# When a tile's result is added into the output: two tiles later in six pieces, or one tile later in two bursts

## The chip, the cores and the metric

The kernel runs on one core of a Trainium2 chip. A core has five engines, each with its own in-order stream of instructions: TensorE (PE, matrix multiply, results go to PSUM banks), VectorE (DVE), ScalarE (ACT), GpSimd (POOL) and SyncE (SP, which issues most DMAs). They meet only through semaphores. The metric is the device time of one execution in microseconds: 732.8 us before the change (median of 3 runs, 730.84 to 734.85).

## The reference

Inputs are x (4 x 256 tokens of 128 numbers), a context of the same shape, a mask, gates and weights. Four blocks follow one another, each with a residual:

```
x = x + tanh(gx0) * mlstm(layernorm(x), ctx, ctx)
x = x + tanh(gf0) * switch_head_attention(layernorm(x))     # 8 heads, 5 experts, top 3
x = x + tanh(gx1) * perceiver_attention(ctx, layernorm(x))  # 16 heads of 64
x = x + tanh(gf1) * moe(layernorm(x))
```

Only the last one is touched by the change. It is a mixture of 8 experts in which every token goes to one:

```
p = softmax(x @ gate_w);  expert = argmax(p);  w = p[expert]
h = gelu(x @ w1[expert] + b1[expert])      # 128 -> 512
y = h @ w2[expert] + b2[expert]            # 512 -> 128
out = w * y
```

## The kernel before, in words

Everything is resident in SBUF. A number that needs more than fp16 is kept as two fp16 halves, high and low, so one exact product is three matmuls (high x high, high x low, low x high).

The last block ("stage d", `pe_d`, `act_d`, `pool_d`, `dve_d`) works on slot tiles. The 8 token tiles of 128 are routed in two groups: `ROUTED` puts token tiles 0 to 5 in group 0 and 6 and 7 in group 1. Tokens of a group are sorted by expert into slots, each expert padded to whole tiles, so group 0 has at most 13 slot tiles and group 1 at most 9: `TILES` = (13, 9), `ALL` = 22. Which expert a slot tile belongs to is only known at run time; it is read from the tile `texp` into registers (`load_experts`, L1515, whose loads are L1521), on PE (address of the weights) and on ACT (address of the bias). `dispatch` (L1500) gathers the tokens of up to 4 slot tiles by matmuls with a one-hot matrix, 512 columns wide.

Slot tile n then goes through these steps, each an instruction or a group of them:

1. `hidden(n)` on PE, L1525: 4 slices f of the hidden layer, 3 matmuls each, into `bank_h[n % 2]`.
2. `gelu(n)` on ACT, L1629: 4 activations into `hf`.
3. `pool_d` on POOL, L1665: the high half `hTh`. `hidden_low(n)` on DVE, L1739: the low half `hTl`.
4. `outputs(n)` on PE, L1545: 2 matmuls for the bias b2 (L1553, L1554), 4 x 3 for the product, into `bank_y[n % 2]`.
5. `y_high(n)` on ACT, L1641: the high half `yh`. `y_low(n)` on DVE, L1743: the low half `yl`.
6. `combine(n)` on PE, L1569: for every token tile of the group (6 or 2) two matmuls (L1579, L1580) that put the rows of y back at their tokens with a one-hot matrix `ohT` (`back_rows(n)` on DVE, L1734) and add them up in PSUM.

`add_out(g)` (L1752) multiplies the sum of a group by the router's weight and adds it to x; SP stores it. The router's weights come from `weigh_exp` on ACT (an Exp, which needs a table load after the Gelus) and `expert_weights` on DVE.

The order of the work is written out by hand. In turn n of the loop PE issues `hidden(n + 2)` and `outputs(n)`. Between the slices of both, `combine_piece` puts the combine of tile n - 2 in six pieces: one token tile (2 matmuls) after each of the slices 0 to 2 of either for group 0, one after slice 0 of either for group 1. The tiles `yh` and `yl` are rings of 3 (`YRING`). ACT in turn n issues `gelu(n + 2)` and then `y_high(n)`; DVE issues `hidden_low(n)`, `y_low(n - 1)`, `back_rows(n + 1)`. Some turns have more: PE reads group 1's experts after turn 8 and gathers group 1's tokens after turns 4 to 6; DVE computes group 1's places in turn 2 (`places`) and its one-hot matrices in turn 4. A wait holds up everything behind it on its engine.

Of the kernel before, what the change touches and what calls it, by code (L numbers as in the profile page):

```python
# [5 lines left out]
ALU = mybir.AluOpType  # L6
ACT = mybir.ActivationFunctionType
AX = mybir.AxisListType
F32 = mybir.dt.float32
F16 = mybir.dt.float16  # L10
# [4 lines left out]
P = 128  # L15
# [38 lines left out]
SLOT_CHUNK = 512  # L54
SLOT_CHUNKS = [(g, at, min(SLOT_CHUNK, SLOTS[g] - at)) for g in range(2) for at in range(0, SLOTS[g], SLOT_CHUNK)]
SLOT_TILES = [(g, j) for g in range(2) for j in range(TILES[g])]
HRING, ORING, YRING = 3, 4, 3


def settle(eng, sem):  # L60
# [55 lines left out]
def build(nc, x, ctx_in, mask, g_x, g_f, w_i, b_i, w_f, b_f, ln_w, Wq0, Wkv0, Ws, Wd, Wo0,  # L116
          gm, bm, gl, bl, Wq1, Wk1, Wv1, Wo1, gate_w, w1, b1, w2, b2, out):
    with ExitStack() as stack:
# [168 lines left out]
        m.te = sb("te", [P, N_TILES])  # L287
        m.texp = sb("texp", [P, N_TILES], mybir.dt.int32)
        m.sel8 = sb("sel8", [P, N_TILES], F16)
        m.yh = sb("yh", [P, YRING, D], F16)  # L290
        m.yl = sb("yl", [P, YRING, D], F16)

        s.x_in = sem("x_in")
        s.ctx_in = sem("ctx_in")
# [875 lines left out]
        def act_c(act):  # L1170
            act.wait_ge(s.maskb_ready, 1)
            act.wait_ge(s.v2_ones, 1)

            def high_norm(bank, tiles, done):
                w = (tiles[1] - tiles[0]) * P
                act.activation(m.xdT[:, slice(*tiles), :].rearrange("p t c -> p (t c)"), bank[:, 0:w], ACT.Copy).then_inc(done, 1)

            def high(it, place, j):
                n, kind = job_no[place], j[0]
                if kind == "lat":  # L1180
                    latent_high(act, j[1])
                if kind in ("ao", "lat"):
                    return
                act.wait_ge(s.c_pj_ready, it * PJ + (n + 1))
                bank = bank_pj2[n % 2]
                if kind == "norm":
                    high_norm(bank, NORM_TILES[j[1]], s.c_pj_hi)
                    return
                if kind == "v":
                    dst, src = m.v2h[:, j[2], j[3] * 8:j[3] * 8 + 8, 0:DH2], heads2(bank[:, :])  # L1190
                elif kind == "k":
                    dst, src = m.k2h[:, j[2] % 2, :], bank[:, :]
                else:
                    dst, src = m.q2h[:, j[2] % 4:j[2] % 4 + 2, :].rearrange("p n c -> p (n c)"), bank[:, :]
                act.activation(dst, src, ACT.Copy).then_inc(s.c_pj_hi, 1)

            def exps(it, p, r, between=None):

                act.wait_ge(s.c_S_ready, it * PAIRS + (2 * p + r // 2 + 1))
                if p >= 1:  # L1200
                    act.wait_ge(s.c_P_lo, it * EXPS + (3 * (p - 1) + r + 1))
                if r == 0 and p % HP2 == 0:
                    act.wait_ge(s.maskbias_ready, it + (p // HP2 + 1))
                if r < 2:
                    src, bias = banks[:, 2:4, r * S:(r + 1) * S], m.maskbias[:, r:r + 1]
                    hi, full = (a.rearrange("p (h c) -> p h c", h=2) for a in (m.Ph[:, p % 2, r, :], m.Pf[:, r, :]))
                else:
                    src, bias = banks[:, 4:6, :].rearrange("p h (k c) -> p h k c", k=2), 0.0
                    hi, full = (a.rearrange("p k (h c) -> p h k c", h=2) for a in (m.Ph[:, p % 2, 2:4, :], m.Pf[:, 2:4, :]))
                act.activation(full, src, ACT.Exp, scale=DH2 ** -0.5, bias=bias)  # L1210
                if between:
                    between()
                act.activation(hi, src, ACT.Exp, scale=DH2 ** -0.5, bias=bias).then_inc(s.c_exp_done, 1)  # L1213

            def step(it, t):
                jobs = c_jobs(t)
                exps(it, t, 0, (lambda: high(it, (t, "c"), jobs["c"])) if "c" in jobs else None)
                exps(it, t, 1)
                if "f" in jobs and jobs["f"][0] == "k":
                    high(it, (t, "f"), jobs["f"])  # L1220
                exps(it, t, 2)
                if t % HP2 == HP2 - 1 and t + 1 < STEPS_C:
                    act.wait_ge(s.c_exp_done, it * EXPS + (3 * t + 2))
                    settle(act, s.settled_act)
                    take_bias(it + (t // HP2 + 1))
                for place in "fh":
                    if place in jobs and jobs[place][0] != "k":
                        high(it, (t, place), jobs[place])

            def take_bias(b):  # L1230
                act.activation(m.maskbias[:, :], m.maskcol[:, b, :], ACT.Copy).then_inc(s.maskbias_ready, 1)

            take_bias(0)

            for p, j in enumerate(BEFORE):
                high(0, (-1, p), j)
            for t in range(SPLIT_AT):
                step(0, t)
            for it in range(B - 1):
                for t in range(SPLIT_AT, SPLIT_AT + HP2):  # L1240
                    step(it, t)
            for t in range(STEPS_C - HP2 + SPLIT_AT, STEPS_C):
                step(0, t)

            weigh_exp(act, 0)
            act.wait_ge(s.const, 2)
            act.activation(m.warm[:, :], m.zero16[:, 0:1], ACT.Gelu)
            for k in range(2):
                row_copy(act, k)
            slots_high(act, 0)  # L1250
            slots_high(act, 1)
            experts = load_experts(act, mybir.EngineType.Activation, 0)
            act.wait_ge(s.xd_new, 1)
            high_norm(bk[4], NEW_TILES, s.xd_copied)
            slots_high(act, 2)
            slots_high(act, 3)
            return experts

        def dve_c(dve, ch, stats):
            dve.wait_ge(s.maskb_ready, 1)  # L1260
# [281 lines left out]
                if between:  # L1542
                    between(f)

        def outputs(pe, n, e, between=None):  # L1545
            pe.wait_ge(s.h_lo, n + 1)
            if n >= 2:
                pe.wait_ge(s.y_lo, n - 1)
# [6 lines left out]
            for f in range(FT):  # L1555
# [1 line left out]
                pe.matmul(o, hh, m.w2h[:, e, f, :], start=False, stop=False)  # L1557
                pe.matmul(o, hh, m.w2l[:, e, f, :], start=False, stop=False)  # L1558
                ins = pe.matmul(o, hl, m.w2h[:, e, f, :], start=False, stop=(f == FT - 1))  # L1559
                if f == FT - 1:  # L1560
                    ins.then_inc(s.y_ready, 1)
                if between:
                    between(f)

        def sum_bank(g, t):

            return (bk[6 + t // 4] if g == 0 else bk[4])[:, t % 4 * P:t % 4 * P + D]

        def combine(pe, n, tiles=None):  # L1569

            g, j = SLOT_TILES[n]
            lo, hi = ROUTED[g]
            tiles = range(hi - lo) if tiles is None else tiles
            for t in tiles:
                if t == 0:
                    pe.wait_ge(s.ohT_ready, n + 1)
                    pe.wait_ge(s.y_lo, n + 1)
                to = m.ohT[:, n % ORING, t * P:(t + 1) * P]
                pe.matmul(sum_bank(g, t), to, m.yh[:, n % YRING, :], start=(j == 0 and t % 4 == 0), stop=False, skip_group_check=True)  # L1579
                ins = pe.matmul(sum_bank(g, t), to, m.yl[:, n % YRING, :], start=False, stop=(j == TILES[g] - 1), skip_group_check=True)  # L1580
                if t == hi - lo - 1:
                    ins.then_inc(s.comb_done, 1)

        def combine_piece(pe, n, k):

            if n >= 0:
                lo, hi = ROUTED[SLOT_TILES[n][0]]
                combine(pe, n, [t for t in range(hi - lo) if t * 6 // (hi - lo) == k])

        RANKS_AT, ROWS_AT, DISPATCH_AT, NUMBERS_AT, LOAD = 0, 2, 4, 8, 4  # L1590

        def pe_d(pe, turn, experts):
            for n in range(2):
                hidden(pe, n, experts[n])
            for n in range(ALL):
                if n + 2 < ALL:
                    hidden(pe, n + 2, experts[n + 2], lambda f: combine_piece(pe, n - 2, f) if f < 3 else None)
                elif n >= 2:
                    for k in range(3):
                        combine_piece(pe, n - 2, k)  # L1600
                outputs(pe, n, experts[n], lambda f: combine_piece(pe, n - 2, 3 + f) if f < 3 else None)
                if n == NUMBERS_AT:
                    experts += load_experts(pe, mybir.EngineType.PE, 1)
                if n == RANKS_AT:
# [3 lines left out]
                for c in range(FIRST_CHUNK[1], len(SLOT_CHUNKS)):  # L1608
                    if n == DISPATCH_AT + c - FIRST_CHUNK[1]:
                        dispatch(pe, c)  # L1610
            combine(pe, ALL - 2)
            combine(pe, ALL - 1)

        def weigh_exp(act, g):
# [21 lines left out]

        def y_high(act, n):
            act.wait_ge(s.y_ready, n + 1)
            if n >= YRING:
                act.wait_ge(s.comb_done, n - YRING + 1)  # L1640
            act.activation(m.yh[:, n % YRING, :], bank_y[n % 2][:, 0:D], ACT.Copy).then_inc(s.y_hi, 1)  # L1641

        def act_d(act, experts):
            gelu(act, 0, experts[0])
            gelu(act, 1, experts[1])
            for n in range(ALL):
# [93 lines left out]

        def y_low(dve, n):
            dve.wait_ge(s.y_hi, n + 1)
            dve.tensor_tensor(m.yl[:, n % YRING, :], bank_y[n % 2][:, 0:D], m.yh[:, n % YRING, :], ALU.subtract).then_inc(s.y_lo, 1)  # L1743

        def expert_weights(dve, ch, g):
            t = slice(*ROUTED[g])
# [13 lines left out]
        def dve_d(dve, ch):  # L1760
            back_rows(dve, 0)
            for n in range(ALL):
# [14 lines left out]
                            one_hot(dve, c + 2)  # L1777
                if n == WEIGHTS_AT:
                    expert_weights(dve, ch, 0)
                if n == TILES[0] + 2:  # L1780
                    add_out(dve, 0)
                if n == ALL - 2:
                    expert_weights(dve, ch, 1)
            y_low(dve, ALL - 1)
            add_out(dve, 1)


# [44 lines left out]
        def _(act):  # L1832
# [74 lines left out]
            after_x1(B - 1)  # L1907
            gate_exp(B - 1)
            act_b(act)
            experts = act_c(act)  # L1910
            act_d(act, experts)


        @block.gpsimd
# [424 lines left out]
```

## Time and profile before

| | us |
|---|---|
| median of 3 runs | 732.8 (730.84 to 734.85) |
| the profiled execution | 730.84 |
| its span in the trace | 729.1 |
| stage d in the trace, first matmul of `hidden(0)` to the end | 663.5 to 729.1 |
| PE busy, share of the span | 565.8, 78% |
| DVE busy | 538.5, 74% |
| ACT busy | 312.3, 43% |
| POOL busy | 382.3, 52% |

All times in the trace are microseconds from the start of the span; the execution is 1.7 us longer than it. A matmul is shown with the time until its result is out, so consecutive ones overlap, and it is their starts that tell the rate. "Idle before" is the time for which the engine had nothing running, with what released it.

### The profile page before, as it was taken

What the parts mean: (1) busy time and instruction counts of PE and PEld (TensorE: products, weight loads), DVE (VectorE), ACT (ScalarE), POOL (GpSimd) and SP (SyncE); (2) the same over time, 40 slices, a digit from 0 to 9 for tenths busy, and PEclk for the clock granted to TensorE, in tenths of its full rate; (3) what the DMA queues carried; (4) which work ended last, traced back from release to release, by engine and by line L of the source; (5) the groups of instructions that cost most, each with busy time, mean ns of one, the idle gap of its engine ahead of it and who ended that gap; (6) DMA issues with size and microseconds to landing.
All of it is one profiled execution on the core that took longest, in us unless ns stands there. A gap on an engine that the chain in (4) does not pass through costs nothing. (4 is left out here: it accounts for less than half of the span.)

```text
span 729.1 us, 15105 instructions
## 1 busy us (share of the span) xinstructions
PE 565.8 (78%) x5579; PEld 380.3 (52%) x5579; DVE 538.5 (74%) x1045; ACT 312.3 (43%) x613; POOL 382.3 (52%) x325
## 2 busy tenths in 40 slices
PE   5399756698648837964714788999999999878897
PEld 5277622254335414433512355667667667666795
DVE  4836899849986995998696667776776776667653
ACT  2433200132123113212401557886887887534554
POOL 5523444606562762658967255666786666642221
PEclk9999987959959977995755789999999999999998
DMA  6311000000000000000411000000000000000000
GB/s 188 104 37 30 30 30 0 0 1 1 1 0 1 0 0 0 0 0 0 144 58 30 0 2 2 2 2 2 2 3 2 2 2 2 2 1 2 2 6 27
DMA packets 14171, 13.07 MB, mean 18 GB/s; under 512 B 3120, under 2 KB 11936, under 8 KB 14112
## 3 DMA queue, kind: packets, MB, share of 16 engines
q1 hardware_dynamic: 14112, 12.25, 5.8%
q8 instruction: 41, 0.67, 0.4%
q14 instruction: 18, 0.15, 0.1%
HBM read 11.72 MB, written 0.52 MB: 17 GB/s over the span
## 5 line engine op out<-in xcount | busy, mean ns | idle before, releaser
L1406 POOL TENSOR_TENSOR attn<-work,attn 128x512 f16<-128x512 f32 (+1 forms) x96 | 142.0, 1481 | 89.7 <-ACT attn L1213 89.5
L756 DVE TENSOR_TENSOR work<-banks,gatev 128x512 f32<-128x512 f32 x120 | 79.0, 681 | 14.6 <-PE banks L506 14.2
L1306 DVE TENSOR_REDUCE nmax<-banks 128x2 bf16<-128x1024 f32 x64 | 77.8, 1216 | 3.0 <-PE banks L1058 1.9
L504 PE MATMUL banks<-weights,xbTh 128*128 128x512 f16 x120 | 49.2, 410 | 29.8 <-DVE work L756 28.0
L884 POOL TENSOR_TENSOR work<-work 128x512 f32<-128x512 f32 x24 | 30.7, 1280 | 63.0 <-DVE work L756 60.8
L1210 ACT ACTIVATE work<-banks,maskbias 128x512 f32<-128x512 f32 x64 | 44.2, 691 | 42.0 <-PE banks L1084 42.0
L1994 PE MATMUL banks<-ident,work 128*128 128x128 f32 x276 | 51.5, 323 | 9.7 <-DVE work L2194 3.0
L529 PE MATMUL banks<-attn 64*128 64x256 f16 x64 | 20.7, 338 | 47.9 <-ACT work L670 38.8
L670 ACT ACTIVATE work<-banks,nm 128x256 f32<-128x256 f32 x64 | 26.7, 473 | 62.4 <-DVE nm L781 62.4
L1102 PE MATMUL banks<-work,attn 128*128 128x65 f16 x512 | 52.0, 196 | 1.6 <-POOL attn L1406 1.0
L1102 PEld LDWEIGHTS banks<-work,attn 128*128 128x128 f16 x512 | 48.3, 100 | 8.1 <-POOL attn L1406 4.5
L1103 PE MATMUL banks<-work,attn 128*128 128x65 f16 x512 | 52.1, 196 | 0.0
L1104 PE MATMUL banks<-work,attn 128*128 128x65 f16 x512 | 51.9, 196 | 0.0
L1103 PEld LDWEIGHTS banks<-work,attn 128*128 128x128 f16 x512 | 48.1, 99 | 1.9 <-issue 0.3
L506 PE MATMUL banks<-weights,xbTl 128*128 128x512 f16 x120 | 48.8, 407 | 0.0
L505 PE MATMUL banks<-weights,xbTh 128*128 128x512 f16 x120 | 48.6, 405 | 0.0
L1104 PEld LDWEIGHTS banks<-work,attn 128*128 128x128 f16 x512 | 48.1, 100 | 0.0
L1994 PEld LDWEIGHTS banks<-ident,work 128*128 128x128 f32 x276 | 38.6, 168 | 17.9 <-issue 7.3
L504 PEld LDWEIGHTS banks<-weights,xbTh 128*128 (+1 forms) x120 | 11.9, 99 | 63.8 <-DVE work L756 56.7
L814 DVE TENSOR_TENSOR work<-work,topm 128x512 f32<-128x512 f32 x40 | 44.3, 1172 | 0.0
L1213 ACT ACTIVATE attn<-banks,maskbias 128x512 f16<-128x512 f32 x64 | 44.3, 692 | 0.0
L888 POOL TENSOR_TENSOR work<-work 128x512 f32<-128x512 f32 x24 | 30.4, 1266 | 23.5 <-DVE work L759 23.4
(321 smaller groups left out, 1842.0 us busy)
## 6 DMA issues: line engine op xcount, KB each, us to landing
stage<-in_L_ffn_w SPq DMA_DIRECT2D x8, 512.0 KB, 3.9
stage<-in_L_ffn_Wkv SPq DMA_DIRECT2D x4, 640.0 KB, 4.0
stage<-in_L_ffn_Wq SPq DMA_DIRECT2D x2, 640.0 KB, 4.7
xt<-in_x SPq DMA_DIRECT2D x1, 512.0 KB, 4.2
ct<-in_ctx SPq DMA_DIRECT2D x1, 512.0 KB, 5.6
wo<-in_L_xattn_Wo SPq DMA_DIRECT2D x1, 512.0 KB
stage<-in_L_xattn_Wv SPq DMA_DIRECT2D x1, 512.0 KB, 3.5
stage<-in_L_xattn_Wq SPq DMA_DIRECT2D x1, 512.0 KB, 3.5
```

What stands on the lines that cost most here:

```text
L504: pe.matmul(o, xh, wh, start=True, stop=False)
L505: pe.matmul(o, xh, wl, start=False, stop=False)
L506: pe.matmul(o, xl, wh, start=False, stop=True).then_inc(s.pj_ready, 1)
L756: dve.tensor_tensor(heads8(m.prod[:, k, e, :]), heads8(bank_pj[c % 2][:, :]), wide(g, DH1), ALU.mult).then_inc(s.prod_ready, 1)
L814: ins = dve.tensor_tensor(heads8(m.prod[:, i, e, :]), heads8(m.ho[:, i, :]), wide(md[:, :, e], DH1), ALU.mult)
L1102: pe.matmul(o, ph, vh, start=(kt == 0), stop=False)
L1103: pe.matmul(o, ph, vl, start=False, stop=False)
L1104: ins = pe.matmul(o, pl, vh, start=False, stop=(kt == KT - 1))
L1213: act.activation(hi, src, ACT.Exp, scale=DH2 ** -0.5, bias=bias).then_inc(s.c_exp_done, 1)
L1306: dve.tensor_reduce(m.nmax[:, p % 2, i, :], banks[:, 6:8, :], AX.X, ALU.max, negate=True).then_inc(s.c_max_done, 1)
L1406: pool.tensor_tensor(m.Pl[:, p % 2, kts, :], m.Pf[:, kts, :], m.Ph[:, p % 2, kts, :], ALU.subtract).then_inc(s.c_P_lo, 1)
L1994: return pe.transpose(dst, src, m.ident[0:src.shape[0], 0:src.shape[0]])
```

## The change

`yh` and `yl` become rings of 2. The combine of tile n - 1 (not n - 2) is issued in turn n, in two parts, after the slices 1 and 2 of `hidden(n + 2)`; nothing stands between the slices of `outputs`. In turns 20 and 21, which have no hidden layer left, the combine of the tile before stands whole ahead of `outputs`. `y_high(n)` now waits for the combine of tile n - 2 (it was n - 3). ACT reads the experts of group 0 at the head of `act_d`, behind its last copy of gathered tokens, instead of between two such copies in `act_c`. On DVE `add_out(0)` comes one turn earlier (14 instead of 15), and `expert_weights` of group 1 moves from turn 20 to the end, between `y_low(21)` and `add_out(1)`. The number of instructions on every engine's data path stays the same.

```diff
-HRING, ORING, YRING = 3, 4, 3
+HRING, ORING = 3, 4
...
-        m.yh = sb("yh", [P, YRING, D], F16)
-        m.yl = sb("yl", [P, YRING, D], F16)
+        m.yh = sb("yh", [P, 2, D], F16)
+        m.yl = sb("yl", [P, 2, D], F16)
...
             slots_high(act, 0)
             slots_high(act, 1)
-            experts = load_experts(act, mybir.EngineType.Activation, 0)
             act.wait_ge(s.xd_new, 1)
             high_norm(bk[4], NEW_TILES, s.xd_copied)
             slots_high(act, 2)
             slots_high(act, 3)
...
-        def combine(pe, n, tiles=None):
+        def combine(pe, n, part=0, parts=1):
             g, j = SLOT_TILES[n]
             lo, hi = ROUTED[g]
-            tiles = range(hi - lo) if tiles is None else tiles
-            for t in tiles:
-                if t == 0:
-                    pe.wait_ge(s.ohT_ready, n + 1)
-                    pe.wait_ge(s.y_lo, n + 1)
+            if part == 0:
+                pe.wait_ge(s.ohT_ready, n + 1)
+                pe.wait_ge(s.y_lo, n + 1)
+            for t in range((hi - lo) * part // parts, (hi - lo) * (part + 1) // parts):
                 to = m.ohT[:, n % ORING, t * P:(t + 1) * P]
...
-        def combine_piece(pe, n, k):
-            if n >= 0:
-                lo, hi = ROUTED[SLOT_TILES[n][0]]
-                combine(pe, n, [t for t in range(hi - lo) if t * 6 // (hi - lo) == k])
...
             for n in range(ALL):
                 if n + 2 < ALL:
-                    hidden(pe, n + 2, experts[n + 2], lambda f: combine_piece(pe, n - 2, f) if f < 3 else None)
-                elif n >= 2:
-                    for k in range(3):
-                        combine_piece(pe, n - 2, k)
-                outputs(pe, n, experts[n], lambda f: combine_piece(pe, n - 2, 3 + f) if f < 3 else None)
+                    back = [1, 2] if n >= 1 else []
+                    hidden(pe, n + 2, experts[n + 2], lambda f: combine(pe, n - 1, f - 1, 2) if f in back else None)
+                elif n >= 1:
+                    combine(pe, n - 1)
+                outputs(pe, n, experts[n])
...
-            combine(pe, ALL - 2)
             combine(pe, ALL - 1)
...
         def y_high(act, n):
             act.wait_ge(s.y_ready, n + 1)
-            if n >= YRING:
-                act.wait_ge(s.comb_done, n - YRING + 1)
+            if n >= 2:
+                act.wait_ge(s.comb_done, n - 1)
...
-        def act_d(act, experts):
+        def act_d(act):
+            experts = load_experts(act, mybir.EngineType.Activation, 0)
             gelu(act, 0, experts[0])
...
-                if n == TILES[0] + 2:
+                if n == TILES[0] + 1:
                     add_out(dve, 0)
-                if n == ALL - 2:
-                    expert_weights(dve, ch, 1)
             y_low(dve, ALL - 1)
+            expert_weights(dve, ch, 1)
             add_out(dve, 1)
```

## Rows read from the trace of the kernel before

**Rows 1.** Busy time by stretch; columns: length, then each engine's time, TensorE clock, DMA.
```profile
663.50:718.40 54.90, 51.21 (x724) 45.02 (x722) 34.13 (x104) 30.53 (x108) 13.46 (x21) 0.97 0.03 10
693.10:696.50 3.40, 3.40 (x35) 3.36 (x33) 1.02 (x4) 1.42 (x5) 0.62 (x1) 0.51 0.02 5
698.90:701.02 2.12, 2.12 (x42) 2.12 (x39) 1.31 (x4) 1.31 (x5) 0.62 (x2) 1.00 0.00 0
710.94:713.40 2.46, 2.46 (x32) 2.00 (x31) 1.31 (x4) 1.42 (x5) 0.62 (x1) 1.00 0.44 130
718.40:729.10 10.70, 5.49 (x61) 4.26 (x60) 3.01 (x11) 3.25 (x9) 0.62 (x1) 0.76 0.04 12
```

**Rows 2.** Waits in stage d: total us, times, the longest.
```profile
PE banks L1537 <- issue: 2.4, 1, 2.4
...
PE banks L1579 <- DVE yl L1743: 1.2, 2, 0.9
```

**Rows 3.** Timeline of turns 10 and 11: start us, us, engine, line, count.
```profile
698.84 0.22 PE L1539 MATMUL banks<-attn,weights 128*128 128x128 f16 x1
...
699.20 1.14 ACT L1634 ACTIVATE work<-banks,b1T 128x128 f32<-128x128 f32 x4 [0.81 <-PE banks L1539]
...
700.21 0.29 ACT L1641 ACTIVATE yh<-banks 128x128 f16<-128x128 f32 x1
...
700.54 0.29 DVE L1743 TENSOR_TENSOR yl<-banks,yh 128x128 f16<-128x128 f32 x1 [0.81 <-ACT yh L1641]
```

**Rows 4.** Timeline of PE, turns 0 and 19: `outputs` first to last, triplets of `hidden`.
```profile
667.14 0.23 PE L1553 MATMUL banks<-b2h,sel 128*128 128x128 f16 x1
...
668.17 0.22 PE L1559 MATMUL banks<-weights,work 128*128 x1
...
717.87 0.23 PE L1537 MATMUL banks<-attn,weights 128*128 128x128 f16 x1
...
718.11 0.23 PE L1537 MATMUL banks<-attn,weights 128*128 128x128 f16 x1
...
718.27 0.23 PE L1539 MATMUL banks<-attn,weights 128*128 128x128 f16 x1
```

**Rows 5.** Timeline of the tail.
```profile
721.50 0.29 DVE L1743 TENSOR_TENSOR yl<-banks,yh 128x128 f16<-128x128 f32 x1 [2.84 <-ACT yh L1641]
...
721.94 0.22 PE L1579 MATMUL banks<-yh,work 128*128 128x128 f16 x1 [0.87 <-DVE yl L1743]
...
722.57 0.69 DVE L1739 TENSOR_TENSOR work<-work 128x512 f16<-128x512 f32 x1
...
725.63 0.26 PE L1579 MATMUL banks<-yh,work 128*128 128x128 f16 x1 [0.36 <-DVE yl L1743]
...
726.25 0.61 DVE L1756 SCALAR_TENSOR_TENSOR xt<-banks,wmax,xt 128x128 f32<-128x128 f32 x2 [0.77 <-PE banks L1580]
```

**Rows 6.** Timeline of ACT at the start of stage d.
```profile
658.82 0.60 ACT L1627 ACTIVATE attn<-banks 128x512 f16<-128x512 f32 x1 [2.49 <-PE banks L1512]
660.40 0.38 ACT L1176 ACTIVATE work<-banks 128x256 f32<-128x256 f32 x1 [0.98 <-issue]
...
663.70 0.28 ACT L1627 ACTIVATE attn<-banks 128x128 f16<-128x128 f32 x1 [0.43 <-PE banks L1512]
664.47 2.18 ACT L1634 ACTIVATE work<-banks,b1T 128x128 f32<-128x128 f32 x8 [0.50 <-PE banks L1539]
```

**Rows 7.** The register loads of L1521 on ACT: duration ns lowest, median, highest.
```profile
L1521 ACTq TENSOR_LOAD <-texp x7: 280/318/907, 658.8 to 690.6; - x7
```

**Rows 8.** Timeline of DVE: `y_low` of tiles 0, 1 and 2, `places` before the last.
```profile
668.73 0.29 DVE L1743 TENSOR_TENSOR yl<-banks,yh 128x128 f16<-128x128 f32 x1 [0.37 <-ACT yh L1641]
...
671.03 0.29 DVE L1743 TENSOR_TENSOR yl<-banks,yh 128x128 f16<-128x128 f32 x1 [1.08 <-ACT yh L1641]
...
674.84 0.28 DVE L1743 TENSOR_TENSOR yl<-banks,yh 128x128 f16<-128x128 f32 x1
```

**Rows 9.** Chain of waits: start us, us; one of the gathering matmuls, 512 columns.
```profile
657.49 0.22 PE banks L1511
```

More of the change, by code:

```diff
@@ L1256, in act_c @@
             slots_high(act, 3)
-            return experts
         def dve_c(dve, ch, stats):
@@ L1543, in hidden, with outputs @@
                     between(f)
-        def outputs(pe, n, e, between=None):
+        def outputs(pe, n, e):
             pe.wait_ge(s.h_lo, n + 1)
@@ L1559, in outputs @@
                 ins = pe.matmul(o, hl, m.w2h[:, e, f, :], start=False, stop=(f == FT - 1))
[L1560 to L1563, printed above, removed]
+            ins.then_inc(s.y_ready, 1)
         def sum_bank(g, t):
             return (bk[6 + t // 4] if g == 0 else bk[4])[:, t % 4 * P:t % 4 * P + D]
-        def combine(pe, n, tiles=None):
+        def combine(pe, n, part=0, parts=1):
             g, j = SLOT_TILES[n]
             lo, hi = ROUTED[g]
-            tiles = range(hi - lo) if tiles is None else tiles
-            for t in tiles:
-                if t == 0:
-                    pe.wait_ge(s.ohT_ready, n + 1)
-                    pe.wait_ge(s.y_lo, n + 1)
-                to = m.ohT[:, n % ORING, t * P:(t + 1) * P]
[L1579 to L1582, printed above, removed]
-        def combine_piece(pe, n, k):
-            if n >= 0:
-                lo, hi = ROUTED[SLOT_TILES[n][0]]
-                combine(pe, n, [t for t in range(hi - lo) if t * 6 // (hi - lo) == k])
+            if part == 0:
+                pe.wait_ge(s.ohT_ready, n + 1)
+                pe.wait_ge(s.y_lo, n + 1)
+            for t in range((hi - lo) * part // parts, (hi - lo) * (part + 1) // parts):
+                to = m.ohT[:, n % ORING, t * P:(t + 1) * P]
+                pe.matmul(sum_bank(g, t), to, m.yh[:, n % 2, :], start=(j == 0 and t % 4 == 0), stop=False, skip_group_check=True)
+                ins = pe.matmul(sum_bank(g, t), to, m.yl[:, n % 2, :], start=False, stop=(j == TILES[g] - 1), skip_group_check=True)
+            if part == parts - 1:
+                ins.then_inc(s.comb_done, 1)
         RANKS_AT, ROWS_AT, DISPATCH_AT, NUMBERS_AT, LOAD = 0, 2, 4, 8, 4
@@ L1638, in y_high @@
             act.wait_ge(s.y_ready, n + 1)
-            if n >= YRING:
-                act.wait_ge(s.comb_done, n - YRING + 1)
-            act.activation(m.yh[:, n % YRING, :], bank_y[n % 2][:, 0:D], ACT.Copy).then_inc(s.y_hi, 1)
-        def act_d(act, experts):
+            if n >= 2:
+                act.wait_ge(s.comb_done, n - 1)
+            act.activation(m.yh[:, n % 2, :], bank_y[n % 2][:, 0:D], ACT.Copy).then_inc(s.y_hi, 1)
+        def act_d(act):
+            experts = load_experts(act, mybir.EngineType.Activation, 0)
             gelu(act, 0, experts[0])
@@ L1742, in y_low @@
             dve.wait_ge(s.y_hi, n + 1)
-            dve.tensor_tensor(m.yl[:, n % YRING, :], bank_y[n % 2][:, 0:D], m.yh[:, n % YRING, :], ALU.subtract).then_inc(s.y_lo, 1)
+            dve.tensor_tensor(m.yl[:, n % 2, :], bank_y[n % 2][:, 0:D], m.yh[:, n % 2, :], ALU.subtract).then_inc(s.y_lo, 1)
         def expert_weights(dve, ch, g):
@@ L1909, in _ @@
             act_b(act)
-            experts = act_c(act)
-            act_d(act, experts)
+            act_c(act)
+            act_d(act)
         @block.gpsimd
```

## The prediction, made before the changed kernel was run

> **What bounds the kernel now.** I read the busy time by stretch first [rows 1]. All it changes is issued in stage d, save that ACT's register loads leave a place ahead of it, so only the last 65.6 us of the 729.1 can move. In 663.5 to 718.4 PE is busy 51.2 of 54.9 us, and two of its tiles show how: 2.12 us with PE busy throughout, and 2.46 us with PE busy throughout but a quarter fewer matmuls. The second is not array time. The starts of two neighbouring triplets of `hidden` lie 0.24 us apart [rows 4], though matmuls with nothing in their way start 0.055 us apart (38 in the 2.12 us tile). So a triplet with a run-time address is limited by PE's own issue, and a tile costs PE 2.1 to 2.5 us whatever the others do. That others don't hold PE is in the waits [rows 2]: PE waited for `yl` twice in the whole stage, 1.2 us, and only in the tail.
>
> **The wait that the change makes.** Count from the start of the last matmul of `hidden(n + 2)`, call it t(n). Before, the path to `yl(n)` was [rows 3]: t = 698.84, gelu(12) from 699.20, `y_high(10)` at 700.21, which is behind the four gelus on ACT (1.37 us after t), `y_low(10)` at 700.54 (+0.33). From the start of a `y_low` to the matmul that it releases is 0.44 us in the tail, 721.50 to 721.94 [rows 5]. Sum 2.14. The other condition of `y_high(n)` is the end of `outputs(n)`: 0.1 from t to its first matmul, 1.03 from first to last (667.14 to 668.17, without pieces of combine between) [rows 4], and 0.36 from a last matmul to the ACT instruction that waits for it (698.84 to 699.20) [rows 3], 1.5 in all against 1.37. At the fully fed rate of 0.055 it would be 0.8 + 0.36 = 1.16, and then the gelus decide. I take 1.38, so yl(n) releases PE at t + 2.15.
>
> Before, the first matmul that needs `yl(n)` stood a whole turn later, 2.1 to 2.5 us of slack. After, it stands behind `outputs(n)` and six matmuls of `hidden(n + 3)`: 0.1 + 1.03 + 0.1 + 2 x 0.24 = 1.7 after t (1.1 at the fed rate). PE is there 0.4 to 1.0 us too early and stops, and behind the stopped matmul are the rest of `hidden(n + 3)`, hence gelu(n + 3), hence `y_high(n + 1)`: the stall closes a loop that feeds itself. The turn's length becomes the loop: 2.15 to the release, then 6 matmuls of combine 0.33, a triplet 0.24, 6 more 0.33, and the last triplet to its last start 0.11, which is 3.15 us in group 0. In group 1 the parts have 2 matmuls: 2.15 + 0.11 + 0.24 + 0.11 + 0.14 = 2.75. Bounds from the same rows: 3.05 and 2.6 with all matmuls at 0.055, 3.3 and 2.9 with 1.5 instead of 1.38.
>
> **Turn by turn**, on the clock of the profiled execution. *Start.* ACT's four loads took from 658.82 (they start with the copy issued before them) to 660.40, 1.6 us [rows 6]. Where they were, they delayed only the copy at 660.40, and ACT waited for PE again before 663.70; what leaves there gains nothing. Now they follow the copy at 663.70: gelu(0) at 665.3 instead of 664.47, +0.8 us, and this is on the path (PE waits for the first tile's gelu). Bound: four at the longest load of 0.907 [rows 7] would give 667.3, +2.8; at the shortest, 0.28, +0.35. I take 0.8, the same loads measured as a group. The Trainium skill (DMA: Bandwidth & Descriptors, "Latency and other measured facts") has a floor of about 600 ns for such a load, by which it would be 2.4 us and +1.6; the trace has a median of 318 ns and the group in 1.6, so the measurement stands.
>
> *Turn 1.* `y_low(0)` began at 668.73 [rows 8]; with +0.8 and 0.44 combine(0) is released at 669.97, and with the 1.0 of the burst t(1) = 670.97. *Turns 2 to 8.* Seven of 3.15, with three additions. `places` stands between `y_low(1)` and `y_low(2)`, which were 3.81 us apart [rows 8] with DVE never waiting; this becomes the length of turn 3, +0.65. The gathering after turns 4 and 5 is four matmuls of 0.22 [rows 9], 0.88, of which the stall (0.4) hides half: +0.45 each. t(8) = 670.97 + 22.05 + 0.65 + 0.9 = 694.57. *Turn 9.* PE reads 9 experts between turns 8 and 9, an idle of 2.4 us [rows 2]. PE is at combine(8) at 1.13 + 2.5 (the idle and one matmul) + 0.5 = 4.2 after t(8); ACT reads the same experts ahead of `y_high(8)`, which at up to 3 x 0.907 [rows 7] less the 1.1 of the gelus they run beside makes `yl(8)` 1.6 later than 2.15, 3.75. PE is the later one; with 1.0 to t(9) 5.2. This idle hides the new wait. *Turn 10.* After that idle the clock was 0.51 from 693.1 to 696.5, the lower level of 1.2 GHz [rows 1]. The idle is the same, so I expect it again; with 0.11 a matmul, twice 0.055, the turn is 14 x 0.11 + 0.36 + 0.33 + 0.44 = 2.65 to the release and 16 x 0.11 = 1.75 after it; for what of it lies outside the 3.4 us, 4.35. *Turns 11 to 13.* 3 x 3.15. *Turns 14 to 19.* 6 x 2.75, +0.1 where `add_out(0)` puts 1.6 us on DVE in turn 14 (DVE has 1.4 us of work in such a turn, so it nearly fits). t(19) = 694.57 + 5.2 + 4.35 + 9.45 + 16.6 = 730.2. Before it was 718.27 [rows 4]: +11.9.
>
> *Tail.* `y_high(19)` stands behind gelu(21) and the Exp's table load as before, so `yl(19)` releases PE 3.67 after t(19) (721.94) [rows 5]. Before, PE then waited for hidden_low(21) at 722.57, which stood behind `expert_weights`; from t(19) to `add_out` it was 7.98. After: combine(19) 0.22, `outputs(20)` 1.1, then 0.35 + 0.33 + 0.44 because combine(20) now stands ahead of `outputs(21)`; 0.22, 1.1, again 1.1, combine(21) 0.2, 0.34 to `add_out`: 8.8 at the full clock, 9.6 with both outputs at the half clock that the tail shows (0.76 over 10.7 us [rows 1]). I take 9.2: +1.2. `expert_weights` (three small instructions between `y_low` and 722.57, some 0.67 us) leaves the path: it lies in the 0.77 that DVE waits for PE before `add_out`. Without that cover it costs 0.67. Ring of 2: `y_high(n)` needs combine(n - 2), which ends before t(n - 1); free.
>
> Sum: 11.9 + 1.2 = +13.1 us. On the profiled 730.84 that is 743.9; it was the fastest of the three, 2.0 under their median, so on the median's scale 732.8 + 13.1 = **745.9**.
>
> **Rivals.** *(a) The clock.* PE now idles in every turn, and the loop may run at 1.2 GHz more often than once. A turn at half clock is 4.35 instead of 3.15, in group 1 about 3.5. If half of the 19 turns fall, 9 x 1 = +9: 755; if all, 764. For it: the one idle of 2.4 us was followed by 3.4 us at 0.51 [rows 1, 2]. Against it: stalls of 0.4 to 1.0 us are far shorter, and 710.94 to 713.40 kept 1.00 [rows 1] with the 30 matmuls of such a turn in 2.46 us, 12.2 per us, as many as the 38 in 3.15 to come (30 in 2.75 are 10.9). The Trainium skill (TensorE: Matmul & The Clock Gate, "Part 1") says that the throttled state is the default and activity releases it; that is the reason to give this a chance at all, and the single fall in this stage agrees with it. Chance 0.10.
>
> *(b) The wait exists but is small.* If PE's issue runs ahead of a matmul that waits, the triplets behind it are fed at 0.055, and if loads and the cold turn are kinder, turns are 3.05 and 2.6, turn 9 is 4.6, turn 10 has no half clock: about -1.2 - 0.9 - 0.6 - 1.2 = 4 less, 742. Bolder: `yl` comes 0.4 us earlier than the path above, turns of 2.75 and 2.45: +5, 738. Chance of under 740: 0.07.
>
> *(c) Not slower.* PE's issue is the limit (0.24 a triplet), so a tile costs 2.45 anyway and the combine's place is free, as long as `yl(n)` is there when PE comes, at t + 1.7. Then t(19) stays, combine in bursts costs nothing, hidden_low(21) loses the 0.67 us of `expert_weights` ahead of it, and ACT's loads are hidden: 732. It decides at 1.7 against 2.15: the whole `y_high`, `y_low` path would have to be 0.45 us shorter than rows 3 and 5 have it. Nothing shortens it: gelu(n + 2) is ahead of `y_high(n)` on ACT in both. Chance 0.04, half of it faster by over 0.5%, since more than 0.67 us would have to come.
>
> *(d) Register loads at 0.9 us each in the new place:* +2 on top, 748; inside the range.
>
> **Numbers.** Forecast with (d) 0.79, (a) 0.10, (b) under 740 0.07, (c) 0.04. The range takes the bounds of the turns (-4, +3), the loads (+2), the tail (0.8) and the scatter of the runs (2 us): 739.5 to 754. Within 0.5% (3.7 us, what a measurement here can tell from nothing) is left to (c) and the lowest end of (b): faster 0.02, same 0.03, slower 0.95.
>
> **What would show it.** In the profile after, PE's L1579 should wait for DVE `yl` L1743 nearly every turn, some 18 times and 6 to 12 us in all, 0.3 to 0.6 each; L1641 starts should be 3.15 apart in group 0 and 2.75 in group 1; gelu(0) 0.8 later; t(19) near 730; `add_out` 8.8 to 9.6 after it. I am wrong if those waits are few, if the starts stay 2.1 to 2.5 apart, or if the clock falls in more than one place of the stage before the tail.

## The result: 742.3 us, and what the profile after shows

The changed kernel took 742.3 us (median of 4 runs, 741.91 to 746.35) against 732.65 (median of 4, 730.84 to 734.85); the ratio is 1.0157, 95% interval 1.0116 to 1.0200. The forecast was 745.9, with a range of 739.5 to 754.0: slower, as forecast, and 3.6 us less so. The profiled execution took 742.66, its span is 740.9 (before: 730.84 and 729.1). Some executions of most kernels are over 1.5% longer than the fastest of the same kernel, at a lower mean clock: the ratios in this document leave these out, the medians do not, and two traces below are of such executions (six pieces one tile later, 754.14 us; `y_high` ahead of gelu, 749.07 us).

A span is not the best ruler here. Executions of one and the same kernel differ by several us, in step with the mean granted clock of TensorE: in the first group of runs below, those of the kernel before with a mean of 0.892 to 0.894 took 727.9 to 728.4 us, those with 0.863 to 0.868 took 737.2 to 741.4. In the traces most of such a difference lies ahead of stage d: ACT's last copy of gathered tokens starts at 663.70 us in the kernel before and at 674.86 in a 754 us execution of a kernel that is the same up to there. So each trace is also measured over stage d alone, from the start of ACT's last copy of gathered tokens (the 128x128 form; at 663.70 in [rows 6]) to the end of the span. Before: 729.1 - 663.70 = 65.4 us. After: 740.9 - 664.42 = 76.5 us. The change costs 11.1 us in stage d; the other 0.7 of the 11.8 between the spans lay ahead of it.

Busy time by stretch of the kernel after (start and end, length, then busy time and number of instructions of PE, PE's weight loads, DVE, ACT and POOL, then TensorE's clock and DMA), to be held against [rows 1]:

```profile
702.75:705.83 3.08, 2.58 (x41) 2.26 (x39) 1.31 (x3) 1.31 (x5) 0.62 (x1) 1.00 0.00 0
717.50:720.20 2.70, 2.50 (x33) 1.93 (x30) 1.00 (x4) 1.39 (x5) 0.62 (x1) 1.00 0.21 64
...
698.00:701.40 3.40, 3.21 (x44) 2.68 (x44) 1.84 (x7) 1.31 (x5) 0.26 (x1) 1.00 0.02 5
728.80:740.90 12.10, 5.40 (x58) 4.19 (x55) 2.83 (x11) 3.36 (x9) 0.62 (x1) 0.75 0.04 11
```

The first is a turn of group 0: 3.08 us where it was 2.12, and PE is no longer busy throughout. The second is cut from group 1. The third begins where PE starts again after its register loads; the clock there is 1.00, where it was 0.51 before. The last is the tail, 1.4 us longer than its counterpart; in both kernels the clock fell to half in it (0.56 from 734.4 to 737.9 here, 0.51 from 723.8 to 727.8 before).

The waits in stage d (us in total, times, the longest), against [rows 2]:

```profile
PE banks L1573 <- DVE yl L1731: 10.9, 19, 2.2
...
PE banks L1535 <- issue: 2.4, 1, 2.4
```

The first combine matmul (L1573 here, L1579 before) waited for `yl` 2 times and 1.2 us before, both in the tail, and 19 times and 10.9 us now. Of the 19, 16 stand in the loop, 7.2 us together: 0.17 to 0.57 us each, and 1.38 in turn 3. The other 3 stand in the tail and make 3.8 us. One turn of the loop in the timeline, against [rows 3]:

```profile
705.72 0.22 PE L1537 MATMUL banks<-attn,weights 128*128 128x128 f16 x1
...
706.08 1.14 ACT L1621 ACTIVATE work<-banks,b1T 128x128 f32<-128x128 f32 x4 [1.77 <-PE banks L1537]
...
707.09 0.29 ACT L1628 ACTIVATE yh<-banks 128x128 f16<-128x128 f32 x1
...
707.42 0.29 DVE L1731 TENSOR_TENSOR yl<-banks,yh 128x128 f16<-128x128 f32 x1 [1.77 <-ACT yh L1628]
...
707.86 0.22 PE L1573 MATMUL banks<-yh,work 128*128 128x128 f16 x1 [0.56 <-DVE yl L1731]
...
708.80 0.22 PE L1537 MATMUL banks<-attn,weights 128*128 128x128 f16 x1
```

Read downwards, this is the whole cost: last matmul of the hidden layer, four gelus (+0.36), `y_high` behind them (+1.01), `y_low` (+0.33), release of PE (+0.44), burst, triplet, burst and triplet until the last matmul of the next hidden layer (+0.94). A burst is the six matmuls of half a combine, a triplet the three of one slice of `hidden`. Sum 3.08, and it begins again. ACT, DVE and PE all show idle time; none is the bound. The ring of dependences is.

In group 1 a different link decides. A burst there has only two matmuls, PE falls back to the rate of its own issue, and `outputs` ends later:

```profile
721.37 0.22 PE L1557 MATMUL banks<-weights,work 128*128 x1
...
721.63 0.28 ACT L1628 ACTIVATE yh<-banks 128x128 f16<-128x128 f32 x1
```

`y_high` starts 0.26 us behind the last matmul of `outputs`, 1.45 us after the last matmul of the hidden layer; in group 0 it was 1.37, with the gelus as what it waited for.

### The profile page after: what moved, and what is told of

Read it like the earlier page. It is cut to its first block and busy times, and to the rows that moved or that the text cites. A ratio compares the mean times of both kernels' runs of the same rounds, so it can differ in the third digit from the quotient of the medians.

```text
span 740.9 us, 15106 instructions
## 1 busy us (share of the span) xinstructions
PE 569.7 (77%) x5579; PEld 380.2 (51%) x5579; DVE 539.7 (73%) x1045; ACT 311.3 (42%) x613; POOL 382.4 (52%) x325
## 5 line engine op out<-in xcount | busy, mean ns | idle before, releaser
L884 POOL TENSOR_TENSOR work<-work 128x512 f32<-128x512 f32 x24 | 30.7, 1280 | 63.5 <-DVE work L756 61.2
L1653 POOL TENSOR_SCALAR work<-work 128x512 f16<-128x512 f32 x22 | 13.9, 630 | 57.5 <-ACT work L1621 57.5
```

## Experiments

Each ran on a chip beside the kernel before, whose median was 731.4, 732.5 and 731.7 us in the three groups (23, 29 and 23 runs). The differences of the smaller edits are below what these runs can tell; there the verdict rests on the trace. "Stage d" is measured as above. It is not free of the clock either: the end of the stage ran in part at half clock in some traces and not in others, so a difference of a few tenths of a us in that column is not the edit's for certain. The next column is the time from ACT's last copy to t(19), the last matmul of the last hidden layer; the one behind it the time from there to `add_out(1)`, the tail.

| kernel | ratio to before, 95% interval | stage d, us | to t(19) | tail |
|---|---|---|---|---|
| before | | 65.4 | 54.6 | 7.98 |
| after | 1.0157 (1.0116 to 1.0200) | 76.5 | 64.3 | 9.33 |
| after, combine two tiles later, first time | 1.0104 (1.0047 to 1.0161) | 65.9 | 56.2 | 6.89 |
| the same, second time | 0.9995 (0.9956 to 1.0034) | 65.8 | 56.1 | 6.90 |
| after, combine behind `outputs` | 1.0022 (0.9987 to 1.0057) | 65.5 | 55.7 | 6.94 |
| before, combine one tile later, six pieces | 1.0154 (1.0100 to 1.0209) | 77.5 | 64.8 | 9.89 |
| after, `y_high` ahead of gelu | 1.0114 (1.0051 to 1.0177) | 72.6 | 61.9 | 7.88 |
| before, ACT's loads late | 0.9995 (0.9960 to 1.0030) | 66.4 | 55.8 | 7.74 |
| before, `expert_weights` last | 0.9977 (0.9937 to 1.0017) | 64.4 | 54.6 | 6.94 |
| before, loads in three parts | 0.9996 (0.9960 to 1.0031) | 64.9 | 54.2 | 7.86 |
| before, three edits | 0.9974 (0.9938 to 1.0009) | 62.8 | 54.1 | 5.82 |
| before, the tail's two edits | 0.9986 (0.9950 to 1.0022) | 63.2 | 54.6 | 5.76 |

**Distance against bursts, first half.** The kernel after, with two bursts, but for the tile two turns back (and so rings of 3, and `add_out(0)` a turn later).

```diff
-                    hidden(pe, n + 2, experts[n + 2], lambda f: combine(pe, n - 1, f - 1, 2) if f in back else None)
+                    hidden(pe, n + 2, experts[n + 2], lambda f: combine(pe, n - 2, f - 1, 2) if f in back else None)
...
-            if n >= 2:
-                act.wait_ge(s.comb_done, n - 1)
+            if n >= YRING:
+                act.wait_ge(s.comb_done, n - YRING + 1)
```

> The kernel after the change, with the combine of tile n - 2 instead of n - 1 in the same two bursts, and rings of 3 for yh and yl; add_out(0) a turn later, as its sum is. ACT's late register loads and expert_weights at the end stay. Theory (the distance of one tile closes a loop outputs, gelu, y_high, y_low, combine): the loop is open again, the waits of the combine for yl vanish outside the tail, the turns go back to 2.1 to 2.5 us; with +0.9 for the loads and -0.6 for expert_weights 733 us. Rival (what costs is that the combine stands in bursts of 6 matmuls in hidden and delays the gelus): stays at 741 to 742.

Measured: 738.2 us in 6 runs. By the time alone this is neither theory. Five of the six had a mean clock of 0.864 to 0.870; the sixth, at 0.882, took 733.4. Stage d took 65.9 us, 10.6 less than after. Because time and trace disagreed, it was run once more, in the next group:

> The same kernel as the first of these experiments (combine of tile n - 2 in two bursts), once more, because its executions had a lower clock before stage d than those of the kernel before. Theory: at the same mean clock its time is that of the kernel before, within 1.5 us (731 to 733), and in the trace stage d takes 65.5 to 66.5 us. Rival (the two bursts cost something): stage d 69 or more, 738 again.

Measured: 732.1 us in 12 runs, ratio 0.9995, stage d 65.8. Its waits:

```profile
PE banks L1573 <- DVE yl L1732: 1.4, 2, 0.9
```

The waits for `yl` are back at 2, as in [rows 2]. Up to t(19) this kernel takes 1.5 us more than the kernel before, and 0.3 more than the kernel that has only the late loads (below); the tail gives 1.1 back, with `expert_weights` at its end and no half clock in `outputs(21)`. So at most some tenths of a us of the 9.8 that the change costs up to t(19) can be the bursts'. The 738 of the first time goes with the lower clock of those five executions; none of them has a trace, so that their extra time lay ahead of stage d, which this edit does not touch, is inferred and not shown.

**Second half.** The kernel before, in six pieces, but one tile back.

```diff
-                    hidden(pe, n + 2, experts[n + 2], lambda f: combine_piece(pe, n - 2, f) if f < 3 else None)
+                    hidden(pe, n + 2, experts[n + 2], lambda f: combine_piece(pe, n - 1, f) if f < 3 else None)
...
-                outputs(pe, n, experts[n], lambda f: combine_piece(pe, n - 2, 3 + f) if f < 3 else None)
+                outputs(pe, n, experts[n], lambda f: combine_piece(pe, n - 1, 3 + f) if f < 3 else None)
```

> The kernel before, with combine_piece of tile n - 1 instead of n - 2 in the same six places; everything else as before (ring of 3, ACT's early loads). Theory: the loop closes as in the kernel after; 2.14 to the release, 0.83 for 3 pairs and 3 triplets behind it, and outputs with pieces inside ends 0.2 later, so turns of 3.0 to 3.15 in group 0 and 2.8 to 2.9 in group 1; less 0.9 for the loads: 741. Rival (bursts cost, not the distance): 733.

Measured: 744.1 us in 7 runs, ratio 1.0154, stage d 77.5, turns of 3.0 to 3.15. Its waits:

```profile
PE banks L1579 <- DVE yl L1742: 12.4, 19, 2.2
```

With the distance of one tile alone, and nothing else of the change, the whole loss is there: 12.1 us in stage d, 10.2 of it up to t(19), against 11.1 and 9.8 for the change. The 744 is 3 us over the 741 expected. Some 1.3 of it are the turns of group 1, which were 3.0 to 3.15 and not 2.8 to 2.9: half of the combine stands between the triplets of `outputs`, and `y_high` starts 0.26 us behind the last of these.

**The same distance in tiles, more of PE's work in between.** The kernel after with its ring of 2; combine(n - 1) behind `outputs(n)`.

```diff
-                    hidden(pe, n + 2, experts[n + 2], lambda f: combine(pe, n - 1, f - 1, 2) if f in back else None)
-                elif n >= 1:
-                    combine(pe, n - 1)
+                    hidden(pe, n + 2, experts[n + 2])
                 outputs(pe, n, experts[n])
+                if n >= 1:
+                    combine(pe, n - 1)
```

> The kernel after the change, ring of 2 and all, with the combine of tile n - 1 issued whole behind outputs(n), instead of in two bursts inside hidden(n + 2) ahead of it. Theory: what counts is how much of PE's own work stands between outputs(n - 1) and the combine that reads its result; one hidden and one outputs more than cover the 2.14 us to the release, so the waits for yl vanish, the ring of 2 costs nothing, and stage d is 65.5 to 66.5 us (732 at the clock of the kernel before). Rival (the ring of 2, or combining one tile later instead of two, costs by itself): turns near 3, stage d 72 or more.

Measured: 731.7 us in 12 runs, ratio 1.0022, stage d 65.5. Its waits:

```profile
PE banks L1573 <- DVE yl L1730: 1.5, 2, 0.9
```

Up to t(19) it takes 55.7 us, as much as the kernel with late loads alone (55.8). So neither the ring of 2 nor "one tile" costs by itself. What counts is the work that PE has between `outputs(n - 1)` and the combine that needs its result: half a hidden layer is too little, a hidden layer and an `outputs` cover it.

**What the loop is made of.** The kernel after, with ACT's order turned round.

```diff
+                y_high(act, n)
                 if n + 2 < ALL:
                     gelu(act, n + 2, experts[n + 2])
...
-                y_high(act, n)
```

> The kernel after the change, with ACT issuing y_high(n) ahead of gelu(n + 2) instead of behind it. Theory: in the closed loop y_high stands behind four gelus, 1.37 us after the last matmul of hidden(n + 2) starts; ahead of them it waits only for outputs(n), some 1.2 us after it, so the release comes at 1.97 instead of 2.14 and turns of group 0 shrink from 3.08 to 2.9, group 1 the same; and y_high(19) is no longer behind the Exp's table load. 738.5 to 740, against 742.3. Rival (outputs, not the gelus, end the wait of y_high): turns stay at 3.08; or gelu(n + 2), now later, becomes what PE waits for and turns grow.

Measured: 742.4 us in 4 runs, of 737.65 at a mean clock of 0.889 to 749.07 at 0.863; the kernel after took 741.9 to 743.3 at 0.881 to 0.883, this one 739.7 at 0.882. Stage d 72.6, 3.9 less than after: 2.4 up to t(19), although turn 1 ran at half clock in this trace, and 1.4 in the tail, where `y_high(19)` no longer stands behind the Exp's table load and `outputs(21)` ran at the full clock. A turn of group 0:

```profile
702.28 0.28 ACT L1628 ACTIVATE yh<-banks 128x128 f16<-128x128 f32 x1 [1.32 <-PE banks L1557]
...
705.10 0.28 ACT L1628 ACTIVATE yh<-banks 128x128 f16<-128x128 f32 x1 [1.51 <-PE banks L1557]
```

The turns of group 0 are 2.82 us, `y_high` now waits for the last matmul of `outputs` (L1557) and not for gelus, and the wait for `yl` falls from 10.9 to 7.0 us. In group 0 the path is what it was taken for: shortening a link by 0.25 shortens a turn by as much. In group 1 the turns 15 to 19 stay at 2.8 us (2.81 in the mean, 2.84 after), and they have to: there `y_high` waited for `outputs` already and starts 0.26 us behind its last matmul in both kernels (0.41 once). So the rival named ahead of the run holds in group 1. The loop stays closed in both; `outputs` alone is long enough to keep PE waiting.

**The loads at the start.** The kernel before with the one edit of the change in ACT's stream.

> The kernel before, with ACT's register loads for group 0 moved behind its last copy of gathered tokens, as in the change; nothing else. Theory: the first gelu 0.9 us later and everything behind it with it: 733.5. Rival (PE has slack there, or the first tile's lateness is absorbed by PE's issue-bound turns): 732.6, with the first gelu later but the last tile not.

Measured: 731.8 us in 12 runs, ratio 0.9995, stage d 66.4, 1.0 more. The time cannot tell the two theories apart; the trace can. ACT at the start of stage d:

```profile
662.70 0.28 ACT L1625 ACTIVATE attn<-banks 128x128 f16<-128x128 f32 x1 [0.43 <-PE banks L1510]
664.39 2.17 ACT L1632 ACTIVATE work<-banks,b1T 128x128 f32<-128x128 f32 x8 [1.41 <-PE banks L1537]
```

From the copy to the first gelu it is 1.69 us, against 0.77 in [rows 6]: +0.92, and 1.0 is there at the end of the stage. (The releaser named is PE, long done by then; ACT was reading its registers.) The next stretches of the same trace:

```profile
663.00:667.00 4.00, 2.17 (x31) 1.67 (x27) 2.48 (x14) 2.17 (x8) 0.97 (x2) 1.00 0.00 2
667.00:670.50 3.50, 3.48 (x36) 3.49 (x37) 2.46 (x5) 1.73 (x7) 1.05 (x2) 0.51 0.00 0
```

Here PE, busy for 2.17 of 4 us, ran the next 3.5 at half clock, and then did not do so after the loads of turn 9 (turns of 4.98 and 2.56 us). The half clock had changed its place, not its number, so the 1.0 at the end is not the lateness alone. But all four traces with late loads and no closed loop (this one, the two of the combine two tiles later, the one behind `outputs`) are 1.1 to 1.6 us longer than before up to t(19): the lateness was not absorbed. The kernel after has the same late loads and no half clock at either place; with `y_high` ahead of gelu it came in turn 1 again.

**The tail.** The kernel before with `expert_weights` of group 1 at the end.

> The kernel before, with expert_weights of group 1 at the end, between y_low(21) and add_out(1), as in the change; nothing else. Theory: hidden_low(21) starts 0.67 us earlier, outputs(21) and the end with it, and the three small instructions lie in DVE's wait for the last combine: 732.0. Rival (they don't fit into that wait): 732.6 or 0.1 more. Also to be read here and in the kernel with late loads: whether the half clock after PE's register loads of turn 9 comes again in a kernel whose turns 0 to 10 are those of before.

Measured: 730.7 us in 12 runs, ratio 0.9977, stage d 64.4: 1.0 less in the trace (theory: 0.67), not resolved in time. `outputs(21)` starts 0.67 us earlier after t(19), 4.38 instead of 5.05, as expected. Most of the rest goes with the clock, which fell to half in the tail of the kernel before and stayed at 1.00 here: the kernel with late loads has the tail of before, ran its `outputs(21)` at the full clock, and needed 7.74 us from t(19) to `add_out` and not 7.98. Its turn 9 and 10 (4.96 and 3.77 us) had the half clock again, as before.

**Loads in three parts.** The kernel before, the loads of turn 8 spread behind the gathers.

```diff
-                if n == NUMBERS_AT:
-                    experts += load_experts(pe, mybir.EngineType.PE, 1)
...
                     if n == DISPATCH_AT + c - FIRST_CHUNK[1]:
                         dispatch(pe, c)
+                        experts += load_experts(pe, mybir.EngineType.PE, 1, c - FIRST_CHUNK[1])
```

> The kernel before, with the register loads of group 1's experts (PE and ACT) in three parts, one behind each of the gathers after turns 4, 5 and 6, instead of all three after turn 8. Theory: the 2.4 us for which PE has nothing to do in turn 9 and the half clock after it (turns 9 and 10 of 4.96 and 3.78 us against 2.12) come from the loads standing in PE's in-order issue with nothing queued ahead of them; behind the gathers (0.9 us of queued matmuls) 0.3 to 1.0 us each are mostly hidden: turns 9 and 10 at 2.1 to 2.5, stage d 3 to 4 us shorter, 728. Rival (each load stops PE by its whole length wherever it stands): 0.5 to 1 us more in each of turns 5, 6, 7, total gain under 1.5.

Measured: 732.0 us in 12 runs, ratio 0.9996, stage d 64.9. Turns 9 and 10 fell to 2.50 and 2.54 us as expected (8.74 before, both together), but turns 5, 6 and 7 grew to 3.84, 3.74 and 3.01 from 3.16, 2.98 and 2.35, and 8, 11 and 12 to 2.5 each from 2.1. The gain of 3.7 was given back but for 0.5, and the 728 expected was not seen. The rival had it for turns 5 to 7: a load of 0.3 to 1.0 us stops PE's issue where it stands, and the matmuls queued ahead of it do not cover it. That turns 8, 11 and 12 grew as well fits PE having lost its lead over its own issue, which the long turns 9 and 10 gave it before; no run tests that.

**A kernel that beats both?** Three edits, and then only the two in the tail.

```diff
-                if n + 3 == ALL:
-                    weigh_exp(act, 1)
                 y_high(act, n)
+                if n + 2 == ALL:
+                    weigh_exp(act, 1)
```

> The kernel before with three edits: the split loads of the run before; expert_weights of group 1 at the end; and the Exp of group 1's router (with its table load of 1.28 us) behind y_high(20) instead of ahead of y_high(19). Theory: the last edit lets yl(19) come 1.3 us earlier and puts the table load beside outputs(21): the tail from the last gelu to add_out shrinks by 1.5 to 2 us; with the other two 726 (0.8 to 1% faster than before). Rival (the table load now holds up y_high(21) and the tail keeps its length): 728.

> The kernel before with two edits in the tail only: expert_weights of group 1 at the end, and the router's Exp of group 1 with its table load behind y_high(20). In the run with split loads as well the tail took 2 us less and the loads gained 0.5. Theory: stage d 63.0 to 63.5 us against 65.4, about 2 us or 0.3% faster than the kernel before, and so the fastest of all. Rival (that tail's gain came with the split loads' other timing, or the Exp now ends later than the last combine): 64.4 as with expert_weights alone.

Measured: 732.2 us and 730.2 us (12 runs each), ratios 0.9974 and 0.9986, stage d 62.8 and 63.2. The tail of the second:

```profile
721.44 0.29 DVE L1743 TENSOR_TENSOR yl<-banks,yh 128x128 f16<-128x128 f32 x1 [1.41 <-ACT yh L1641]
...
722.47 0.28 ACT L1641 ACTIVATE yh<-banks 128x128 f16<-128x128 f32 x1 [1.06 <-PE banks L1559]
...
722.77 1.28 ACT L1617 ACT_TABLE_LOAD   x1
...
724.06 0.22 ACT L1617 ACTIVATE ex<-lgm 128x16 f32<-128x16 f32 x1
```

The Exp's table load now lies beside `outputs(21)`, and PE is not held by `yl(19)`. Stage d is 2.2 us shorter than before, as expected, but the expectation was taken from the trace of the three edits, and in both traces the clock stayed at 1.00 up to `add_out`. Against the tail of before with `outputs(21)` at the full clock (7.74 us) it is 2.0; 1.2 of these lie between this kernel and the one with `expert_weights` last, both at the full clock, and are the Exp's. The 726 expected of the three edits together was missed by what the split loads did not bring. In the time the gain is 0.1 to 0.3% with intervals that hold zero (at equal mean clocks, 0.876 to 0.884, the second took 730.0 in 5 runs and the kernel before 731.7 in 11), so the two are the shortest by the trace, and the timing does not decide it. The Trainium skill (ScalarE: Activation LUTs, "What ACT_TABLE_LOAD costs") puts 1.28 us on the load and another 1.38 on a drain; the 1.28 is in these rows, the drain is not: `y_high` ended at 722.75, and 1.31 us later the Exp was running. For this kernel the measurement decides.

## Why the prediction was right, and where its terms were off

*The mechanism.* Held in group 0 as described, in group 1 with another link. PE waits for `yl` 19 times, 10.9 us (forecast: some 18, 6 to 12 us), 16 times in the loop and 3 in the tail. The release at 2.15 was 2.14, link by link (1.37, 0.33, 0.44), and the distance alone reproduces it. (Its rows, [rows 3], are those of gelu(13) and of tile 11, a turn at the full clock; the prediction names them gelu(12) and tile 10.) Rival (c) is out by the same rows: it needed the path to be 0.45 us shorter.

*The figure.* 742.3 us is inside the range, but it is nearer to rival (b), 742, than to the forecast: turns of 3.08 for its 3.05, and no half clock in turn 10. The terms below that were too high outweigh those that were too low; turn 10 alone is over half of the 2.2 us that the sum missed by up to t(19).

*The length of a turn.* 3.15 was forecast, 3.08 measured. The term behind the release was mis-sized: I gave the triplet behind the wait 0.24 us as in [rows 4], and its matmuls started 0.055 us apart:

```profile
708.19 0.22 PE L1535 MATMUL banks<-attn,weights 128*128 128x128 f16 x1
708.24 0.22 PE L1536 MATMUL banks<-attn,weights 128*128 128x128 f16 x1
708.30 0.22 PE L1537 MATMUL banks<-attn,weights 128*128 128x128 f16 x1
```

The stall pays back what the issue costs: behind the matmul released at 704.77 some thirty in a row started 0.055 us apart, until 706.4, run-time addresses or not. That the instructions behind a waiting matmul are prepared meanwhile is the reading of this; it does not hold behind every wait, as the triplets of `hidden(2)` started 0.25 us apart from 667.49 on, right behind a wait of 1.76 us for ACT. This was part of rival (b). The Trainium skill (TensorE: Matmul & The Clock Gate, the table at its head) gives PE a queue of 64 instructions; these rows agree with it in kind.

*Group 1.* Its six turns were 16.9 us, forecast 16.6. Here the forecast chose the wrong link: it took 1.38 us to `y_high` for both groups, though its own sum for the way over `outputs` was 1.5. From t(n) to the last matmul of `outputs(n)` it was 0.80 to 0.95 us in turns 8 to 13, and the gelus decide; in turns 14 to 18 it was 1.19 to 1.24, and `y_high` came 0.26 later, so 1.45 to 1.5 after t(n).

*The half clock of turn 10.* This step failed. I expected 4.35 us because an idle of 2.4 us had been followed by 3.4 us at 0.51; the idle came again, also 2.4, and the clock stayed at 1.00, so the turn took 3.09: 1.3 us less, the largest single error. Of the ten traces that have this load whole after turn 8 (its idle was 2.4 us in nine and 1.9 behind `outputs`), six have the half clock right behind it (before; the two of the combine two tiles later; behind `outputs`; `expert_weights` last; the tail's two edits) and four do not (after; six pieces one tile later; `y_high` ahead; late loads). One sighting was taken for a rule. All three kernels with the closed loop are among the four; whether the loop has to do with it stays open, since the late loads are the fourth and have no loop. With the half clock the change would, by an estimate from these rows, have cost some 12.4 us in stage d.

*The gathers of turns 4 and 5.* 3.6 us each were forecast, 3.28 and 3.09 measured, 0.8 less together: again because `outputs`, prepared during the stall, took 0.8 us and not 1.03, so the stall could hide nearly all of a gather. *Places, turn 3*: 3.81 forecast, 4.10 measured; one of its small DVE instructions, the cast, took 0.60 us and not 0.16, and two others differed by 0.09 more and 0.23 less. *Turn 9*: 5.2 forecast, 4.99 measured.

*The start.* +0.8 forecast, +0.91 measured: 1.68 from the copy to the first gelu (664.42 to 666.10), before 0.77. *The tail.* From t(19) to `add_out` 9.2 us forecast, 9.33 measured (728.76 to 738.09). The terms that the prediction lists add up to 9.1 at the full clock, not to its 8.8, so the 9.2 had less room for the half clock than it says. Only `outputs(21)` ran at the half clock, and `expert_weights` in the wait of DVE as said: it ends at 737.79, the last combine at 737.98.

*The sum.* t(19) was 64.3 us after ACT's last copy; forecast 66.5. With the tail that makes 11.1 us in stage d against 13.1. That is 2.0 of the 3.6 us by which the forecast was too high. The rest is the base: I put the 13.1 on the median of the runs, 732.8, where on the profiled execution it gives 743.9 (measured 742.66). The profiled span moved 11.8 and the medians 9.65; the difference is within what executions of one kernel scatter.

## What to carry to other kernels

When a consumer is moved nearer to its producer on the same engine, add up the round trip through the other engines (here 2.14 us: gelus in front, two halves, two handovers) and compare it with the engine's own work that stands in between; if the work is less, the difference is paid in every turn, however idle each engine looks. Take the links for each kind of turn anew: the same loop ran over the gelus in group 0 and over `outputs` in group 1. Count in work, not in tiles or buffers: one tile's distance was free behind `outputs` and cost some 10 us in the middle of the hidden layer ahead of it. And when a kernel's runs scatter by more than an edit is worth, measure the stage in the trace, from a fixed instruction, and compare the clock inside the stage too: a tail at half clock in one trace and not in the other was up to a third of one edit's gain here.

## What the runs showed of the hardware that I had not expected

- A triplet with a run-time address starts every 0.24 us when PE is fed in order. Behind a matmul that waited for `yl` the matmuls of the same triplets start 0.055 us apart; behind the wait of `hidden(2)` for ACT they did not (0.25 a triplet). The trace of the kernel before shows two register operations of 46 ns with each triplet of `hidden` (FUSED_REGOPS at L1537 and L1539) and none with the matmuls of `combine`.
- After an idle of PE of 1.9 to 2.4 us at the same place the clock fell to 0.51 in six traces and stayed at 1.00 in four. In the tail `outputs(21)` ran at half clock in the kernels before and after and at full clock in the two with the tail's edits.
- A register load behind 0.9 us of queued matmuls was not hidden: three loads moved there lengthened turns 5, 6 and 7 by 2.1 us together, and turns 8, 11 and 12 by 1.1 more.
- Executions of one kernel on one chip took 727.9 to 741.4 us, in step with their mean granted clock (0.894 to 0.864).
